# Moving the second word read to ScalarE and the row division to GpSimd in a two-layer graph attention

## The chip, the cores and the metric

The kernel runs on one core of a Trainium2 chip. The metric is the device time of one execution in microseconds (us). Several runs were timed, and one more execution was recorded by the hardware profiler. Engines are named TensorE (PE in the rows), ScalarE (ACT), VectorE (DVE), GpSimd (POOL) and SyncE (SP).

## What is computed

Two layers of graph attention over 8192 nodes with 64 features, each with a normalisation in front and a residual behind. `adj` is an 8192 x 8192 matrix of 0 and 1; `slope` is 0.2 in layer 0 and 0.01 in layer 1.

```python
h = maximum(layernorm(x), 0)
Wh = h @ W
e = leaky_relu((Wh @ a1)[:, None] + (Wh @ a2)[None, :], slope)
attention = softmax(where(adj > 0, e, very_negative), axis=1)
x = x + elu(attention @ Wh)          # once per layer
```

A row of `adj` that is all zero makes its softmax uniform, so such a row gives the mean of `Wh` over all nodes.

## The kernel before

Rows are worked in 64 tiles of 128. The leaky ReLU has two slopes, so the softmax numerator of a pair (i, j) is one product of a factor of i and a factor of j where the sum is positive ("steep"), and another where it is negative ("shallow"). The kernel therefore needs, per tile, a 0/1 matrix of neighbours with a positive sum, and one of those with a negative sum. Each is multiplied on TensorE by prepared values (`steep_values`, `shallow_values`, with a last column for the denominator) into `acc[0]` and `acc[1]`.

For each tile and each of 8 chunks of 1024 columns:

- GpSimd issues a load of the chunk of `adj` (L291), converted on the way to bf16, into one of 16 slots (`load_adj`, layer 0 only). A slot is free once TensorE has packed what was in it.
- VectorE turns it into a 0/1 mask (`masks`, L769, layer 0 only).
- ScalarE computes the sign of threshold against row value (`signs`, L380) into one of 4 slots.
- TensorE packs mask and sign, 16 bits to a word, by small matmuls with powers of two (`pack_chunk`, L552). Chunks 0 to 3 go to `pack[0]` and 4 to 7 to `pack[1]`. The packed mask of layer 0 is kept in `packed` and serves layer 1 too, where only signs are packed.

Then the words of a tile are read from PSUM half by half (`read_words`): in layer 0 ScalarE reads half 0 (L432 the mask words, L434 the sign words), and VectorE half 1 (L813, L817). In layer 1 VectorE reads the sign words of both halves (L817). VectorE splits them into steep and shallow words (`split_words`, L828, L831) and unpacks each into a matrix (`unpack`, L847, eight instructions each). TensorE multiplies (`product`, L565): 64 matmuls steep, then 64 shallow, with the packing of later chunks put between them: during the steep product of tile k chunks 4 to 7 of tile k+1, during the shallow one chunks 0 to 3 of tile k+2.

Behind a product the sums are scaled out of PSUM (`scaled_sums`, L419 and L420 on ScalarE; `shallow_sums`, L858 and L859 on VectorE in layer 1). The `epilogue` of tile k-1 runs on VectorE in its step for tile k: L877 adds the parts to `total`, L883 flags an empty row, L884 and L885 give the reciprocal of the denominator, L886 divides, and L887 adds the mean for an empty row. Each step counts up `epi`. GpSimd's `rows` waits for the last of them and computes min with 0 (L302), max with 0 less 1 (L303), the residual (L308) and, after ScalarE's exponential of the min (`negative_exp`, L439), the output rows (L314). SyncE loads `x_in` and stores `x_out`. In layer 0 GpSimd puts the eight loads of a later tile between the `rows` of two tiles.

Every engine runs its own queue in an order written by hand; semaphores alone tie them together. ScalarE's order in tile k of layer 0 is: sign 4 of tile k+1, the shallow sums of tile k-1, the word read of half 0, signs 5 to 7, signs 0 and 1 of tile k+2, the steep sums of tile k, the exponential of tile k-1, signs 2 and 3 of tile k+2. VectorE's is: unpack shallow, a mask, the epilogue of tile k-1, four masks, the word read of half 1, split, unpack steep, three masks.

Between the layers the rows are loaded again and centred (`centre`, L626 to L628) on VectorE, and normalised; TensorE forms `Wh`, and the thresholds of the new layer are prepared.

## Time and profile before

| | us |
|---|---|
| median of 3 runs | 1462.23 (1461.46 to 1469.04) |
| the profiled execution | 1459.9 |
| its span, first to last instruction | 1458.2 |
| TensorE busy | 1317.0 |
| ScalarE busy | 1265.0 |
| VectorE busy | 1179.5 |
| GpSimd busy | 524.3 |

Layer 0 lies between about 80 and 794 us of the span, layer 1 between about 863 and the end. The stretches 120 to 700 and 880 to 1440 hold nothing but steady tiles of one layer each. A busy time counts overlapping instructions of one engine once, so the mean duration of an instruction can be longer than the distance from its start to the next one's.

### The profile page before, as it was taken

The page shows a single profiled execution, that of the slowest core. Times are in us where ns is not written, and L with a number is a line of the kernel's source. Part 1 is how long each engine was busy: PE and PEld are TensorE (multiplying, and loading weights), DVE is VectorE, ACT ScalarE, POOL GpSimd, SP SyncE. Part 2 cuts the span into 40 slices and gives each one's busy share as a digit, 9 for nine tenths or more (in the row PEclk, how much of TensorE's full clock was granted, in tenths as well). Part 3 has the DMA queues.
Part 4 walks back from the last instruction along what each step waited for, and adds up shares of the span by engine and source line. Part 5 has one row for each costly group of instructions (what it writes and reads, how often), then busy time and mean ns, then how long its engine had stood idle before and what let it go on. Part 6 is the DMA issues. An engine that isn't in the chain of part 4 may idle for free.

```text
span 1458.2 us, 78745 instructions
## 1 busy us (share of the span) xinstructions
PE 1317.0 (90%) x28890; PEld 1307.4 (90%) x28890; DVE 1179.5 (81%) x4199; ACT 1265.0 (87%) x1765; POOL 524.3 (36%) x1028
## 2 busy tenths in 40 slices
PE   0439999999999999999997529999999999999998
PEld 0439999999999999999997429999999999999998
DVE  2787988988989888988997787777777777777776
ACT  0379999899999999999994479999999999999994
POOL 2024565656666656666552001111111111111112
PEclk9859999999999999999999659999999999999999
DMA  9068999999999999999996020000000000000000
GB/s 176 20 165 143 209 197 192 209 200 199 200 200 204 199 200 201 203 199 202 200 199 118 9 118 7 7 7 7 7 7 7 7 7 7 7 7 7 7 7 12
DMA packets 129100, 156.10 MB, mean 107 GB/s; under 512 B 62752, under 2 KB 63008, under 8 KB 128544
## 3 DMA queue, kind: packets, MB, share of 16 engines
q0 software_dynamic: 73728, 134.25, 51.3%
q1 hardware_dynamic: 55328, 21.26, 5.9%
q8 instruction: 28, 0.46, 0.1%
q14 instruction: 16, 0.13, 0.0%
HBM read 285.41 MB, written 4.26 MB: 199 GB/s over the span
## 4 chain that ended last, share of the span: by engine, by line
PE 88%; DVE 4%; issue 1%; ACT 0%; POOL 0%; DVEq 0%; POOLq 0%; ACTq 0%
PE acc_steep L565 34%; PE acc_shallow L565 33%; PE pack L552 20%; PE feat L521 1%; ACT sign L380 0%; DVE late L636 0%; DVE work L847 0%; DVE adj_in L777 0%; DVE adj_in L744 0%; DVE adj_in L742 0%; DVE adj_in L646 0%; DVE adj_in L628 0%; DVE late L626 0%; PE turn L508 0%; DVE total L877 0%
## 5 line engine op out<-in xcount | busy, mean ns | idle before, releaser
L380 ACT ACTIVATE sign<-thresholds,s_row 128x1024 bf16<-128x1024 f32 x1024 | 1084.6, 1143 | 2.5 <-PE pack L552 2.5
L565 PE MATMUL acc_steep<-steep_values,work 128*128 128x130 f16 x8192 | 565.5, 221 | 8.5 <-DVE work L847 6.8
L565 PE MATMUL acc_shallow<-shallow_values,work 128*128 128x130 f16 x8192 | 559.3, 220 | 0.3 <-issue 0.3
L565 PEld LDWEIGHTS acc_steep<-steep_values,work 128*128 128x128 fp8e4 x8192 | 484.2, 98 | 10.5 <-issue 7.7
L565 PEld LDWEIGHTS acc_shallow<-shallow_values,work 128*128 128x128 fp8e4 x8192 | 480.7, 97 | 0.4 <-issue 0.4
L552 PE MATMUL pack<-powers,sign 128*128 128x8 bf16 x8192 | 441.0, 167 | 13.2 <-ACT sign L380 8.9
L552 PEld LDWEIGHTS pack<-powers,sign 128*128 128x128 bf16 x8192 | 386.7, 96 | 13.8 <-issue 13.7
L291 POOL DMA_DIRECT2D adj_in<-in_adj x512 | 289.8, 569 | 181.1 <-PE pack L552 107.4
L302 POOL TENSOR_SCALAR e_mid<-e_mid 128x64 f32<-128x64 f32 x128 | 75.4, 589 | 629.6 <-DVE e_mid L887 629.4
L552 PE MATMUL pack<-powers,adj_in 128*128 128x8 bf16 x4096 | 265.9, 167 | 14.8 <-ACT sign L380 11.9
L552 PEld LDWEIGHTS pack<-powers,adj_in 128*128 128x128 bf16 x4096 | 246.3, 96 | 15.9 <-issue 15.8
L847 DVE TENSOR_SCALAR work<-shallow_words 128x512 uint16<-128x512 uint16 x1024 | 225.7, 292 | 16.6 <-PE acc_shallow L565 16.4
L847 DVE TENSOR_SCALAR work<-steep_words 128x512 uint16<-128x512 uint16 x1024 | 231.7, 295 | 0.0
L769 DVE TENSOR_SCALAR adj_in<-adj_in 128x1024 bf16<-128x1024 bf16 x512 | 200.2, 436 | 20.9 <-DMA adj_in<-in_adj 11.6
L817 DVE TENSOR_SCALAR sign_words<-pack 128x256 uint16<-128x256 f32 x192 | 80.2, 418 | 30.7 <-PE pack L552 30.6
L314 POOL TENSOR_TENSOR x_out<-e_mid 128x64 f32<-128x64 f32 x128 | 58.7, 458 | 84.6 <-ACT e_mid L439 69.9
L858 DVE TENSOR_SCALAR sums<-acc_shallow,scale_c 128x65 f32<-128x65 f32 x64 | 18.3, 286 | 85.7 <-PE acc_shallow L565 85.7
L877 DVE TENSOR_REDUCE total<-sums 128x65 f32<-128x260 f32 x128 | 76.8, 600 | 0.1
L828 DVE TENSOR_TENSOR steep_words<-packed_adj,sign_words 128x512 uint16<-128x512 uint16 x128 | 54.5, 426 | 27.6 <-DVE sign_words L817 26.5
L419 ACT ACTIVATE sums<-acc_shallow,scale_c 128x65 f32<-128x65 f32 x64 | 20.2, 316 | 57.0 <-PE acc_shallow L565 57.0
L303 POOL TENSOR_SCALAR e_mid<-e_mid 128x64 f32<-128x64 f32 x128 | 66.7, 521 | 0.0
L308 POOL TENSOR_TENSOR e_mid<-e_mid,x_in 128x64 f32<-128x64 f32 x128 | 50.8, 397 | 36.1 <-POOL e_mid L303 28.2
(163 smaller groups left out, 678.5 us busy)
## 6 DMA issues: line engine op xcount, KB each, us to landing
adj_in<-in_adj POOLq DMA_DIRECT2D x512, 256.0 KB, 7.2
thresholds<-threshold SPq DMA_DIRECT2D x4, 2048.0 KB, 9.1
x_in<-in_x SPq DMA_DIRECT2D x64, 32.0 KB, 5.3
x_after_layer<-x_out SPq DMA_DIRECT2D x64, 32.0 KB, 4.0
x_in<-x_after_layer SPq DMA_DIRECT2D x64, 32.0 KB, 1.7
out_x<-x_out SPq DMA_DIRECT2D x64, 32.0 KB, 1.5
packed_adj<-in_x SPq DMA_DIRECT2D x2, 512.0 KB, 20.0
adj_in<-x_after_layer SPq DMA_DIRECT2D x2, 512.0 KB, 4.6
```

Of the source, the lines that this page charges most:

```text
L291: pool.dma_start(adj_in[:, slot, :], adj[rows_of_k, c * CHUNK:(c + 1) * CHUNK]).then_inc(adj_loaded[slot], 16)
L302: nc.gpsimd.tensor_scalar(e_mid[:, 1, :], e_mid[:, 0, :], 0.0, None, ALU.min).then_inc(neg_ready, 1)
L303: nc.gpsimd.tensor_scalar(e_mid[:, 3, :], e_mid[:, 0, :], 0.0, -1.0, ALU.max, ALU.add).then_inc(elu_step, 1)
L314: nc.gpsimd.tensor_tensor(x_out[:], e_mid[:, 3, :], e_mid[:, 2, :], ALU.add).then_inc(out_ready, 1)
L380: nc.scalar.activation(sign[:, c % SIGN_SLOTS, :], thresholds[:, c * CHUNK:(c + 1) * CHUNK], ACT.Sign, bias=s_row[:, bass.ds(k, 1)]).then_ ...
L552: mm = pe.matmul(pack[half][:, kind, at * WORDS:(at + 1) * WORDS], tiles[:, slot, b * P:(b + 1) * P], powers[:], start=True, stop=True)
L565: mm = pe.matmul(acc[w][:, 0:values.shape[2] * C1], work[:, w, b, :], values[:, b, :, :].rearrange("p t c -> p (t c)"), start=(b == 0), st ...
L769: nc.vector.tensor_scalar(adj_in[:, slot, :], adj_in[:, slot, :], 0.0, None, ALU.is_gt).then_inc(mask_ready, 1)
L817: nc.vector.tensor_scalar(sign_words[:, half * HW:(half + 1) * HW], pack[half][:, 1, :], float(2 ** BITS - 1), 0.5, ALU.add, ALU.mult).the ...
L828: nc.vector.tensor_tensor(steep_words[:], here, sign_words[:], ALU.bitwise_and).then_inc(split_step, 1)
L847: ins = nc.vector.tensor_scalar(to[:, :, b * WORDS:(b + 1) * WORDS], words, shift, TWO_TWICE, op, ALU.bitwise_and)
L877: ins = nc.vector.tensor_reduce(total[:], sums[:, 0:parts, :].rearrange("p t c -> p c t"), AX.X, ALU.add)
```

## The change

In layer 0 ScalarE reads the words of half 1 as well, between the steep sums and the exponential; VectorE reads none there. In both layers VectorE's epilogue ends with the reciprocal, so `EPI_STEPS` is 3. GpSimd multiplies the mean by the flag of the empty row, multiplies the total by the reciprocal, waits for both on a new semaphore `row_step`, adds them, waits again, and goes on with the min. Before layer 1 VectorE waits for the last `row_step` of layer 0 ahead of an instruction that overwrites `total`.

```diff
-        EPI_STEPS = 5
+        EPI_STEPS = 3
@@ GpSimd, rows
                     pool.wait_ge(epi, EPI_STEPS * (n + 1))
                     pool.nop(nofuse=True)
+                    nc.gpsimd.tensor_scalar(e_mid[:, 3, :], mean_wh[:], e_small[:, 0:1], None, ALU.mult)
+                    nc.gpsimd.tensor_scalar(e_mid[:, 0, :], total[:, 0:F], e_small[:, 2:3], None, ALU.mult
+                                            ).then_inc(row_step, 1)
+                    pool.wait_ge(row_step, 2 * n + 1)
+                    pool.nop(nofuse=True)
+                    nc.gpsimd.tensor_tensor(e_mid[:, 0, :], e_mid[:, 0, :], e_mid[:, 3, :], ALU.add
+                                            ).then_inc(row_step, 1)
+                    pool.wait_ge(row_step, 2 * n + 2)
+                    pool.nop(nofuse=True)
                     nc.gpsimd.tensor_scalar(e_mid[:, 1, :], e_mid[:, 0, :], 0.0, None, ALU.min).then_inc(neg_ready, 1)
@@ ScalarE
-                def read_words(k):
+                def read_words(k, half):
...
-                    act.wait_ge(chunk_packed, k * CHUNKS + HALF_CHUNKS)
+                    act.wait_ge(chunk_packed, k * CHUNKS + (half + 1) * HALF_CHUNKS)
...
-                    nc.scalar.copy(packed[:, bass.ds(k * TW, HW)], pack[0][:, 0, :])
-
-                    nc.scalar.activation(sign_words[:, 0:HW], pack[0][:, 1, :], ACT.Copy,
-                                         bias=float(2 ** BITS - 1) / 2, scale=0.5).then_inc(words_read[0], 1)
+                    nc.scalar.copy(packed[:, bass.ds(k * TW + half * HW, HW)], pack[half][:, 0, :])
+
+                    nc.scalar.activation(sign_words[:, half * HW:(half + 1) * HW], pack[half][:, 1, :], ACT.Copy,
+                                         bias=float(2 ** BITS - 1) / 2, scale=0.5).then_inc(words_read[half], 1)
@@ ScalarE, tile
                         if c == HALF_CHUNKS and next1:
-                            read_words(k + 1)
+                            read_words(k + 1, 0)
...
                     scaled_sums(k, 0, narrow)
+                    if next1:
+                        read_words(k + 1, 1)
                     if not first:
                         negative_exp(k - 1)
@@ ScalarE, ahead of the first tile
                     if c == HALF_CHUNKS + 1:
-                        read_words(0)
+                        read_words(0, 0)
                 for c in range(HALF_CHUNKS):
                     signs(1, c)
+                    if c == 1:
+                        read_words(0, 1)
@@ VectorE, ahead of layer 1
+                if l == 1:
+                    dve.wait_ge(row_step, 2 * TILES)
                 link(nc.vector.tensor_tensor(total[:, 0:F], w_twice, w_twice, ALU.mult))
@@ VectorE, read_words
-                    if l == 0 and half == 0:
+                    if l == 0:
                         return
                     n = l * TILES + k
                     dve.wait_ge(chunk_packed, n * CHUNKS + (half + 1) * HALF_CHUNKS)
-                    if l == 0:
-                        nc.vector.tensor_copy(packed[:, bass.ds(k * TW + half * HW, HW)], pack[half][:, 0, :])
-                    if not (l == 0 and isinstance(k, int) and k == 0):
-                        dve.wait_ge(split_step, 2 * n)
+                    dve.wait_ge(split_step, 2 * n)
@@ VectorE, epilogue
                     then(nc.vector.reciprocal(inv, full))
-                    then(nc.vector.tensor_scalar(e_mid[:, 0, :], total[:, 0:F], inv, None, ALU.mult))
-                    then(nc.vector.scalar_tensor_tensor(e_mid[:, 0, :], mean_wh[:], empty, e_mid[:, 0, :],
-                                                        ALU.mult, ALU.add))
```

## Rows read from the trace of the kernel before

**Rows 1.** The page: busy time and share by engine; one group, with mean ns

```profile
PE 1317.0 (90%) x28890; PEld 1307.4 (90%) x28890; DVE 1179.5 (81%) x4199; ACT 1265.0 (87%) x1765; POOL 524.3 (36%) x1028
...
L380 ACT ACTIVATE sign<-thresholds,s_row 128x1024 bf16<-128x1024 f32 x1024 | 1084.6, 1143 | 2.5 <-PE pack L552 2.5
```

**Rows 2.** Windows: stretch, its length, busy us of PE, PEld, DVE, ACT, POOL, clock

```profile
400.00:700.00 300.00, 299.40 (x7135) 298.58 (x7133) 269.12 (x947) 276.67 (x417) 182.75 (x334) 1.00 1.12 201
...
1100.00:1440.00 340.00, 340.00 (x7188) 340.00 (x7186) 261.89 (x1052) 333.95 (x409) 61.69 (x149) 1.00 0.03 7
```

**Rows 3.** Waits, 120 to 700 us: who for whom, total us, times, longest us

```profile
POOL e_mid L302 <- DVE e_mid L887: 81.3, 49, 8.0
...
ACT sums L419 <- PE acc_shallow L565: 46.6, 53, 1.2
...
POOL adj_in L291 <- PE pack L552: 13.6, 19, 2.6
```

**Rows 4.** Timeline of ScalarE, first layer: start us, us, what [idle before]

```profile
410.49 0.37 ACT L432 CAST packed_adj<-pack 128x256 f32 x1
410.75 0.39 ACT L434 ACTIVATE sign_words<-pack 128x256 uint16<-128x256 f32 x1
411.03 5.30 ACT L380 ACTIVATE sign<-thresholds,s_row 128x1024 bf16<-128x1024 f32 x5
...
416.62 0.25 ACT L439 ACTIVATE e_mid<-e_mid 128x64 f32<-128x64 f32 x1
```

**Rows 5.** Timeline of VectorE, the same tile

```profile
413.19 0.16 DVE L885 RECIPROCAL e_small<-e_small 128x1 f32<-128x1 f32 x1
...
416.70 0.43 DVE L828 TENSOR_TENSOR steep_words<-packed_adj,sign_words 128x512 uint16<-128x512 uint16 x1 [0.23 <-DVE sign_words L817]
...
419.35 1.09 DVE L769 TENSOR_SCALAR adj_in<-adj_in 128x1024 bf16<-128x1024 bf16 x3
```

**Rows 6.** The chain of work that ended last, the same tile

```profile
420.51 0.38 PE pack L552 x16
```

**Rows 7.** Timelines of ScalarE, GpSimd, VectorE and TensorE, one tile of layer 1

```profile
1213.60 0.25 ACT L439 ACTIVATE e_mid<-e_mid 128x64 f32<-128x64 f32 x1
...
1212.98 0.37 POOL L302 TENSOR_SCALAR e_mid<-e_mid 128x64 f32<-128x64 f32 x1 [7.00 <-DVE e_mid L887]
...
1213.98 0.43 POOL L308 TENSOR_TENSOR e_mid<-e_mid,x_in 128x64 f32<-128x64 f32 x1 [0.23 <-POOL e_mid L303]
...
1212.05 0.16 DVE L885 RECIPROCAL e_small<-e_small 128x1 f32<-128x1 f32 x1
...
1212.54 0.28 DVE L887 SCALAR_TENSOR_TENSOR e_mid<-mean_wh,e_small,e_mid 128x64 f32<-128x64 f32 x1
...
1214.26 0.43 DVE L831 TENSOR_TENSOR shallow_words<-packed_adj,steep_words 128x512 uint16<-128x512 uint16 x1
...
1216.18 0.34 PE L552 MATMUL pack<-powers,sign 128*128 128x8 bf16 x8
```

**Rows 8.** Timelines of ScalarE and VectorE at the start of layer 0

```profile
95.83 6.34 ACT L380 ACTIVATE sign<-thresholds,s_row 128x1024 bf16<-128x1024 f32 x6
...
99.62 0.42 DVE L828 TENSOR_TENSOR steep_words<-packed_adj,sign_words 128x512 uint16<-128x512 uint16 x1
```

**Rows 9.** Timeline of VectorE at the turn between the layers

```profile
794.41 1.22 DVE L626 TENSOR_REDUCE late<-adj_in 128x16 f32<-128x1024 f32 x1 [4.31 <-issue]
...
801.63 1.75 DVE L626 TENSOR_REDUCE late<-adj_in 128x24 f32<-128x1536 f32 x1 [0.24 <-DVE e_mid L887]
```

**Rows 10.** Timelines of ScalarE and GpSimd at the end of the kernel

```profile
1454.61 0.26 ACT L439 ACTIVATE e_mid<-e_mid 128x64 f32<-128x64 f32 x1 [5.81 <-POOL e_mid L302]
...
1454.21 0.37 POOL L302 TENSOR_SCALAR e_mid<-e_mid 128x64 f32<-128x64 f32 x1 [4.22 <-DVE e_mid L887]
...
1455.20 0.32 POOL L308 TENSOR_TENSOR e_mid<-e_mid,x_in 128x64 f32<-128x64 f32 x1 [0.23 <-POOL e_mid L303]
```

**Rows 11.** Instructions grouped by line, 120 to 700 us: busy us, mean ns

```profile
L302 POOL TENSOR_SCALAR e_mid<-e_mid 128x64 f32<-128x64 f32 x54 | 44.6, 825 | 81.5 <-DVE e_mid L887 81.3
```

More of the change, by code:

```diff
@@ L156, in two_layer_graph_attention @@
         elu_step = sem("elu_step")
+        row_step = sem("row_step")
         norm_ready = sem("norm_ready")
```

## The prediction

> **What bounds the kernel now.** I read the page's busy shares first. TensorE is busy 90% of the span, ScalarE 87%, VectorE 81% [rows 1]. An average over unlike stages decides nothing, so the windows came next: in the steady part of the first layer TensorE is busy 299.4 us of 300, in that of the second 340.0 of 340, both at granted clock 1.00 [rows 2]. So in both layers TensorE sets the pace, and VectorE time that is freed cannot shorten a tile by more than the 0.6 us in 300 that TensorE still idles. The question is only what TensorE will have to wait for afterwards. That depends on the second-busiest engine and on GpSimd, so I read the waits of the first layer [rows 3], then the timelines of one tile of each layer [rows 4 to 7], then the start, the turn between the layers, and the end, where no TensorE work covers anything [rows 8 to 10], and the grouped instructions for one mean [rows 11].
>
> In the first layer ScalarE waits 46.6 us in 53 tiles, 0.88 us a tile, for the shallow product [rows 3]. That is real slack, taken once a tile. GpSimd waits for the division (L887), 81.3 us in 49 tiles with one of 8.0 in it, so about (81.3 - 8.0) / 48 = 1.5 us a tile [rows 3]. In the second layer ScalarE is busy 333.95 of 340 us, 409 instructions at 11 a tile being 37 tiles, so it idles (340 - 333.95) / 37 = 0.16 us a tile [rows 2]. There ScalarE could not take more work, but the change gives it none in that layer; it only makes the argument of its `negative_exp` later.
>
> **Part 1: ScalarE reads the second half (first layer).** Per tile VectorE loses L813 and L817 and ScalarE gains a copy and a scaled copy of the same shape as L432 and L434. From the start of L432 to the next sign is 411.03 - 410.49 = 0.54 us [rows 4]. They go between `scaled_sums(k, 0)` and `negative_exp(k - 1)`, and lie inside the 0.88 us that ScalarE waits: cost 0, with 0.34 us left. Without that cover it would be 0.54 x 62 = 33 us.
>
> Queued behind them on ScalarE are the exponential and the signs. Signs come 0.54 us later for the rest of the tile, until the wait for the shallow product sets ScalarE's phase again.
>
> VectorE's `split_words` now waits for ScalarE. The reads start where the exponential starts now, 416.62, and end 0.26 + 0.39 later, 417.27 [rows 4]. With 0 to 0.23 us for the signal (VectorE's own step from L817 to L828 shows 0.23) the split begins at 417.27 to 417.50 instead of 416.70 [rows 5], 0.57 to 0.80 us late. What is late next is the steep unpack and the mask behind it: the first of three masks that took 1.09 us together began at 419.35 and took some 0.43 us (a third, and an estimated 0.07 of overlap), ended at 419.78, and would end at 420.35 to 420.58 [rows 5]. TensorE packs that chunk (the fourth, at the end of the shallow product) at 420.51 [rows 6]. So it is between 0.16 early and 0.07 late, and a late pack in one tile gives the next tile the same credit, since ScalarE's phase is set before that pack. Bounds 0 and 0.07 x 62 = 4 us; I take 1 us, as most of the interval is on the early side.
>
> At the start nothing covers. VectorE's split of tile 0 began at 99.62. ScalarE now reads after four of the six signs that begin at 95.83, spaced (6.34 - 1.14) / 5 = 1.04 us: 95.83 + 4.16 = 99.99, plus 0.65 for the reads, plus 0 to 0.23: 100.64 to 100.87 [rows 1, 8]. TensorE's first product waits for it: **+1.1 us**.
>
> **Part 2: GpSimd divides (both layers).** VectorE loses L886 and L887. GpSimd gains two multiplies by a per-row factor and an add, each pair with a semaphore between, ahead of the min (L302). No row shows a GpSimd multiply by a factor from memory. From below it is the min of the same 128x64 shape, 0.37 us; from above the same min beside VectorE's masks, 825 ns [rows 7, 11]. In the second layer the chain runs where VectorE reads PSUM (L817), so I take 0.37 there. A GpSimd add is 0.32 us alone, 0.43 beside VectorE, and a step from one to the next across a semaphore leaves 0.22 to 0.23 [rows 7, 10].
>
> Second layer, one tile [rows 7]. The reciprocal ends at 1212.05 + 0.16 = 1212.21. GpSimd sees VectorE's result 0.16 us after it (L887 ended 1212.82, L302 began 1212.98), so it begins at 1212.37. Two multiplies 0.74, gap 0.23, add 0.32, gap 0.22: the min begins at 1213.88 instead of 1212.98, **0.90 us later**, and ends at 1214.25. ScalarE starts the exponential 0.03 us after such an end (1454.58, 1454.61) [rows 10]: 1214.28 instead of 1213.60. The min is now the last thing there; ScalarE waits about 0.7 us, and with 0.16 us of idle it does not get that back. It runs shifted by a constant phase instead. What is late next is the sign behind it: begins 0.14 later (0.25 less the 0.11 by which neighbours overlap, rows 4), takes 1.143 us [rows 1], ends at 1215.56, and with up to 0.23 us for the signal is there at 1215.79. TensorE packs that chunk at 1216.18 [rows 7]: **0.39 us to spare**. Cost in the second layer: 0, for as long as the chain is no more than 0.39 us longer than that. Without the cover, every 0.1 us costs 62 x 0.1 = 6 us.
>
> First layer. The reciprocal of that tile ended at 413.19 + 0.16 = 413.35 [rows 5], GpSimd begins at 413.51. Beside VectorE's masks, at 825 ns for each one-input operation, 2 x 0.825 + 0.23 + 0.43 + 0.22 + 0.825 = 3.36, the min ends at 416.87; the exponential's new place is 416.62 + 0.54 = 417.16 [rows 4]. Covered by 0.29 us even at that price. GpSimd's queue behind it: x_out follows the exponential, so it and the eight adjacency loads of L291 go 0.54 us later; GpSimd's wait of 1.5 us for VectorE shrinks by 0.54 and by the 0.62 that its first operation comes sooner, leaving about 0.4 us a tile. The loads stay at one set per tile, only later in phase; the masks that they feed have VectorE's new idle time before the split in front of them. GpSimd is also held now and then for up to 2.6 us ahead of a load (13.6 us in 19 waits, put down to TensorE's pack) [rows 3]. With 0.4 us of room that delay now reaches the exponential about five times: bounds 0 and 5 x (2.6 - 0.4 - 0.29) = 10 us; the signs' own lead takes most of it, I take 1 us. SP's x_in load waits for the second elu_step, 0.9 us later in a tile of 9 or 10.7 us: nothing.
>
> At the turn VectorE's own chain is the path [rows 9]: without L886 and L887 the epilogue of tile 62 ends 0.6 us sooner ahead of L626 at 794.41, and that of tile 63 0.7 us sooner ahead of L626 at 801.63. The new wait on row_step ends about 1.1 us after the reciprocal, far ahead of the work that it guards, behind a centring of more than 3 us. **-1.3 us** if the 4.31 us of unexplained idle ahead of 794.41 stays as it is. At the end of the kernel the 0.90 us of chain are bare: **+0.9 us**.
>
> **Sum.** +1.1 + 1 + 0 + 1 - 1.3 + 0.9 = +2.7, say +3 us on the profiled execution's 1459.9 (span 1458.2). The median of the runs is 1462.2, 2.3 us above that execution; 1462.2 + 3 = **1465**. With the bounds 0 to 4, 0 to 10, and 0 to -1.3 it lies between 1463 and 1478; I stay near the low end, since the bounds of 4 and 10 suppose the worst in every tile. A measurement here tells a change from none at about 0.5%, 7 us.
>
> **A rule that speaks against it.** GpSimd's min takes 825 ns [rows 11] beside the masks and 0.37 us elsewhere, so the two engines do disturb each other. The Trainium skill (SBUF — State Buffer, "Who interferes with whom") says that GpSimd and VectorE share a pair of ports under an exclusive lock, and that a VectorE instruction with two SBUF inputs holds off a GpSimd one that reads SBUF until it is finished. By that rule the new min, beginning beside L828, would lose 0.38 us up to the start of L831 at 1214.26, or more; by the row of L308, which ran into L831 from 1213.98 in 0.43 us, it loses 0.11 against 0.32 alone [rows 7, 10].
>
> **The rivals.**
> - *Slower: the chain misses the sign in the second layer.* Both multiplies cost what L302 costs in the first layer. Then it is 2 x (0.825 - 0.37) = 0.91 longer, 0.52 us past the spare 0.39, a tile: 62 x 0.52 = 32 us. It decides from 0.39 us upward; half-way through that stretch is +16 us: about **1481**, from 1465 to 1497. For it: a factor from memory is in no row. Against: that 825 comes beside masks, which the second layer has none of. Chance 0.12.
> - *Slower: the new min is held until both of VectorE's word operations (L828, L831) are through.* Then it begins at 1214.69 and ends at 1215.06 [rows 7]; exponential 1215.09, sign there at 1215.09 + 0.14 + 1.14 + 0.23 = 1216.60, 0.42 late x 62 = 26: **1491**. Against: L308 in the same place. This is the lock of the Trainium skill's page in its full form; the trace so far agrees only in that there is a disturbance. Chance 0.05.
> - *Slower: the mask of the fourth chunk is late in the first layer.* If split and unpack are lengthened by GpSimd's later work by another 0.15 us, the mask is 0.2 us late, 62 x 0.2 = 12: **1477**. Chance 0.08.
> - *Faster: VectorE was on the path.* TensorE idles 0.6 us in 300, so the first layer's 680 us give 1.4 at most, the second nothing; the turn gives 1.3, and 4.3 if its idle stretch goes too: 1462 - 7 = **1455**. Against: that stretch has no cause in the change. Chance 0.03.
> - *No change*, the sum above, own range 1459 to 1471: chance 0.72.
>
> **Numbers.** The predicted time is 1465. The range reaches down to 1458 for run-to-run scatter and up to 1481, the middle of the first rival; left out are its upper half (0.06), the lock (0.05), the faster case (0.03). Faster by over 0.5%: 0.03; slower: 0.12 + 0.05 + 0.08 less the cheap part of the first = 0.23; within: 0.74.
>
> **What the profile after would show.** TensorE still at 299 of 300 and 340 of 340 in the two steady windows; ScalarE's wait for the shallow product down from 0.88 to about 0.34 us a tile; GpSimd's wait for VectorE down to about 0.4; in the second layer the exponential waiting for GpSimd about 0.7 us after the sums, with no TensorE wait on signs behind it. Wrong, if TensorE's pack waits for signs or masks in every tile, or if the new GpSimd multiplies take 0.6 us or more in the second layer.

## The result: 0.8% slower, and the profile after

| | us | ratio to before |
|---|---|---|
| before, median of 4 runs | 1462.97 (1461.46 to 1469.04) | |
| after, median of 4 runs | 1475.46 (1473.58 to 1476.57) | 1.0076 (1.0045 to 1.0107) |
| profiled execution after | 1473.58, span 1471.8 | |

The chain of waits of each trace, cut at TensorE's own landmarks, shows where the 13.6 us of span went. Layer 0 runs from the first steep product of its tile 0 to the shallow product of its tile 62, the turn from there to the first steep product of layer 1, and layer 1 from there to its last shallow product. Differences are to before.

| stage, us | before | after | difference | forecast |
|---|---|---|---|---|
| start | 102.27 | 103.51 | +1.24 | +1.1 |
| layer 0 | 680.63 | 689.97 | +9.34 | +2 |
| turn | 86.64 | 84.80 | -1.84 | -1.3 |
| layer 1 | 578.24 | 582.19 | +3.95 | 0 |
| end | 10.42 | 11.33 | +0.91 | +0.9 |

Two stages went as forecast to a fraction of a microsecond, the turn to 0.5, and both layers were missed. First the page, its busy times by engine [rows 1]:

```profile
PE 1324.4 (90%) x28890; PEld 1309.6 (89%) x28890; DVE 1067.3 (73%) x3815; ACT 1300.5 (88%) x1893; POOL 695.4 (47%) x1412
```

VectorE gave up 112 us and GpSimd took on 171 us. The two steady windows, with the columns of [rows 2]:

```profile
400.00:700.00 300.00, 296.57 (x7022) 294.03 (x7020) 225.66 (x824) 288.05 (x467) 219.52 (x412) 1.00 1.11 198
1100.00:1440.00 340.00, 339.70 (x7130) 338.57 (x7127) 246.32 (x966) 331.44 (x409) 104.78 (x259) 1.00 0.03 7
```

TensorE is still the bound, at the same granted clock of 1.00, but in layer 0 it now idles 3.4 us of 300 instead of 0.6. The forecast wanted 299 here. The waits from 120 to 700 us [rows 3] say for what:

```profile
DVE steep_words L841 <- ACT sign_words L444: 74.4, 51, 2.5
DVE adj_in L785 <- DMA adj_in<-in_adj: 54.0, 75, 2.0
POOL e_mid L303 <- DVE e_small L898: 30.3, 43, 7.6
...
POOL adj_in L292 <- PE pack L566: 24.3, 59, 2.6
ACT sums L429 <- PE acc_shallow L579: 21.0, 47, 1.1
...
PE acc_steep L579 <- issue: 5.4, 25, 0.2
```

ScalarE's slack was spent as planned: its wait for the shallow product is 21.0 / 47 = 0.45 us a tile. VectorE's split now waits for ScalarE. TensorE, however, waits for no engine in these rows. Its idle time is 25 gaps of 0.2 us put down to "issue", that is, to nothing these rows show. Where they lie is seen in the chain of waits of one pass of TensorE's two-tile loop (start, us, what):

```profile
404.20 0.48 PE pack L566 x16
404.68 0.21 issue
404.89 1.10 PE acc_steep L579 x16
...
415.34 0.38 PE pack L566 x16
415.72 0.96 PE acc_steep L579 x16
...
426.53 0.24 issue
426.77 1.10 PE acc_steep L579 x16
```

The loop's body is two tiles, and the gap stands at every second tile only: at the step from the end of the body back to its beginning. In the middle of the body (415.34) the same hand-over from shallow to steep has no gap and a pack of 0.38. At the same place before, the gap is 0.04, but the first steep group takes 1.10 us here too, and 0.95 in the middle of the body, so some of the step back shows in the kernel before as well:

```profile
442.44 0.04 issue
442.49 1.10 PE acc_steep L565 x16
```

Next VectorE in that tile, answering to [rows 5]:

```profile
401.19 0.43 DVE L841 TENSOR_TENSOR steep_words<-packed_adj,sign_words 128x512 uint16<-128x512 uint16 x1 [0.56 <-ACT sign_words L444]
...
403.62 1.09 DVE L785 TENSOR_SCALAR adj_in<-adj_in 128x1024 bf16<-128x1024 bf16 x3
```

The first of these three masks is that of the fourth chunk. It ends near 403.62 + 0.43 = 404.05. In the chain TensorE's pack of that chunk begins at 404.20, which would be 0.15 us later, but a piece of the chain begins where the modelled end of the matmul before it lies. TensorE's weight loads (PEld) have starts of their own. The shallow group, the pack behind it and the first steep weights, after:

```profile
403.09 0.94 PEld L579 LDWEIGHTS acc_shallow<-shallow_values,work 128*128 128x128 fp8e4 x16
404.11 0.10 PEld L566 LDWEIGHTS pack<-powers,adj_in 128*128 128x128 bf16 x1
...
404.87 0.19 PEld L579 LDWEIGHTS acc_steep<-steep_values,work 128*128 128x128 fp8e4 x3 [0.28 <-issue]
```

The same before, in the tile of [rows 5, 6]:

```profile
419.39 0.94 PEld L565 LDWEIGHTS acc_shallow<-shallow_values,work 128*128 128x128 fp8e4 x16
420.29 0.10 PEld L552 LDWEIGHTS pack<-powers,adj_in 128*128 128x128 bf16 x1
...
420.90 0.36 PEld L565 LDWEIGHTS acc_steep<-steep_values,work 128*128 128x128 fp8e4 x6
```

Before, the pack starts 0.90 us behind the shallow group's start, and the mask had ended at 419.78, 0.51 us ahead of it. After, it is 1.02 us, and the pack starts 0.06 us behind the mask's end: the mask holds TensorE, by 0.12 us. From the pack to the steep weights it is then 0.76 us instead of 0.61. The sequencer, which takes TensorE's instructions in order, has rows that the waits don't list. After, its wait ahead of that pack, then the first instruction of the step back to the loop's beginning and the last one ahead of the steep weights (one instruction a row: ns shortest, middle, longest; us of the first start and the last):

```profile
L560 PEldq EVENT_SEMAPHORE  x1: 887/887/887, 403.2 to 403.2; - x1
```
```profile
L600 PEldq ALU_OP  x1: 32/32/32, 404.2 to 404.2; - x1
```
```profile
L576 PEldq EVENT_SEMAPHORE  x1: 51/51/51, 404.8 to 404.8; - x1
```

The sequencer stands 0.89 us in the wait, until 0.04 after the mask's end. The step back takes it 0.63 us, from 404.21 to 404.84, and the steep weights load 0.03 us later. Before, the step takes the same 0.63 us, but it begins 0.10 us ahead of the pack's first matmul, and after 0.07 behind it. In the median of 28 passes the pack is 0.13 us late and the step costs 0.17 us more than before: 0.30 a pass, 9 us in the loop's 30 passes.

In layer 1 the first steep group of every second tile is long, in the chain of waits after, and again not in the tile between:

```profile
1201.09 1.09 PE acc_steep L579 x16
...
1210.31 0.96 PE acc_steep L579 x16
...
1219.41 1.10 PE acc_steep L579 x16
```

Before, no such group stood there: the one at 1208.57 took 0.96 us. One tile of layer 1 on VectorE, GpSimd, ScalarE and TensorE after, answering to [rows 7]:

```profile
1213.74 0.16 DVE L898 RECIPROCAL e_small<-e_small 128x1 f32<-128x1 f32 x1
...
1215.55 0.42 DVE L841 TENSOR_TENSOR steep_words<-packed_adj,sign_words 128x512 uint16<-128x512 uint16 x1 [0.23 <-DVE sign_words L830]
...
1214.08 0.45 POOL L303 TENSOR_SCALAR e_mid<-mean_wh,e_small 128x64 f32<-128x64 f32 x1 [5.79 <-DVE e_small L898]
...
1215.58 0.61 POOL L312 TENSOR_SCALAR e_mid<-e_mid 128x64 f32<-128x64 f32 x1 [0.17 <-POOL e_mid L308]
...
1216.23 0.26 ACT L449 ACTIVATE e_mid<-e_mid 128x64 f32<-128x64 f32 x1 [0.45 <-POOL e_mid L312]
1216.39 3.23 ACT L390 ACTIVATE sign<-thresholds,s_row 128x1024 bf16<-128x1024 f32 x3
...
1217.92 0.34 PE L566 MATMUL pack<-powers,sign 128*128 128x8 bf16 x8
```

From the reciprocal's end (1213.90) to the min (1215.58) it is 1.68 us; 1.67 had been forecast. The sign behind the exponential ends at 1216.39 + 1.14 = 1217.53, again ahead of its pack (by 0.39), and the next, 1.04 later, at 1218.57, some 0.5 ahead of the last pack of the body. The packs are on time here, no row names an engine that makes TensorE wait, and the layer is 3.95 us longer. What is later is the sequencer's step back: it begins at 1218.74, behind that last sign, 0.31 us ahead of the pack's first matmul, where before it began 0.56 ahead. In the median the first steep matmul follows the pack's first by 0.36 us at the loop's end, and by 0.20 in the middle of the body and in all tiles before. The grouped instructions of GpSimd, layer 0 first, then layer 1 [rows 11]:

```profile
L303 POOL TENSOR_SCALAR e_mid<-mean_wh,e_small 128x64 f32<-128x64 f32 x53 | 53.1, 1003 | 30.8 <-DVE e_small L898 30.3
```
```profile
L312 POOL TENSOR_SCALAR e_mid<-e_mid 128x64 f32<-128x64 f32 x61 | 30.3, 498 | 10.1 <-POOL e_mid L308 10.1
L303 POOL TENSOR_SCALAR e_mid<-mean_wh,e_small 128x64 f32<-128x64 f32 x61 | 27.5, 451 | 411.9 <-DVE e_small L898 411.9
```

### The profile page after: what moved, and what is told of

It is laid out like the page before. It is cut to its first block, busy times and chain, and to the rows that moved or that the text cites. A ratio compares the mean times of both kernels' runs of the same rounds, so it can differ in the third digit from the quotient of the medians.

```text
span 1471.8 us, 78896 instructions
## 1 busy us (share of the span) xinstructions
PE 1324.4 (90%) x28890; PEld 1309.6 (89%) x28890; DVE 1067.3 (73%) x3815; ACT 1300.5 (88%) x1893; POOL 695.4 (47%) x1412
## 4 chain that ended last, share of the span: by engine, by line
PE 87%; DVE 3%; issue 2%; ACT 1%; POOL 0%; DVEq 0%; POOLq 0%; ACTq 0%
PE acc_steep L579 34%; PE acc_shallow L579 33%; PE pack L566 20%; PE feat L535 1%; ACT sign L390 0%; DVE late L640 0%; DVE late L650 0%; DVE work L860 0%; DVE adj_in L793 0%; DVE adj_in L760 0%; DVE adj_in L758 0%; DVE adj_in L660 0%; PE turn L522 0%; DVE adj_in L642 0%; DVE total L890 0%
## 5 line engine op out<-in xcount | busy, mean ns | idle before, releaser
L292 POOL DMA_DIRECT2D adj_in<-in_adj x512 | 297.9, 585 | 175.5 <-PE pack L566 121.9
L303 POOL TENSOR_SCALAR e_mid<-mean_wh,e_small 128x64 f32<-128x64 f32 x128 | 90.9, 710 | 473.4 <-DVE e_small L898 472.9
L860 DVE TENSOR_SCALAR work<-steep_words 128x512 uint16<-128x512 uint16 x1024 | 240.5, 304 | 0.0
L841 DVE TENSOR_TENSOR steep_words<-packed_adj,sign_words 128x512 uint16<-128x512 uint16 x128 | 55.1, 431 | 111.5 <-ACT sign_words L444 96.9
L830 DVE TENSOR_SCALAR sign_words<-pack 128x256 uint16<-128x256 f32 x128 | 53.9, 421 | 72.3 <-PE pack L566 72.2
L324 POOL TENSOR_TENSOR x_out<-e_mid 128x64 f32<-128x64 f32 x128 | 50.2, 392 | 48.4 <-ACT e_mid L449 32.1
L312 POOL TENSOR_SCALAR e_mid<-e_mid 128x64 f32<-128x64 f32 x128 | 59.2, 462 | 21.4 <-POOL e_mid L308 21.4
L313 POOL TENSOR_SCALAR e_mid<-e_mid 128x64 f32<-128x64 f32 x128 | 64.2, 501 | 0.0
L318 POOL TENSOR_TENSOR e_mid<-e_mid,x_in 128x64 f32<-128x64 f32 x128 | 44.8, 350 | 36.2 <-POOL e_mid L313 28.5
```

The source lines that it names most:

```text
L292: pool.dma_start(adj_in[:, slot, :], adj[rows_of_k, c * CHUNK:(c + 1) * CHUNK]).then_inc(adj_loaded[slot], 16)
L303: nc.gpsimd.tensor_scalar(e_mid[:, 3, :], mean_wh[:], e_small[:, 0:1], None, ALU.mult)
L312: nc.gpsimd.tensor_scalar(e_mid[:, 1, :], e_mid[:, 0, :], 0.0, None, ALU.min).then_inc(neg_ready, 1)
L313: nc.gpsimd.tensor_scalar(e_mid[:, 3, :], e_mid[:, 0, :], 0.0, -1.0, ALU.max, ALU.add).then_inc(elu_step, 1)
L830: nc.vector.tensor_scalar(sign_words[:, half * HW:(half + 1) * HW], pack[half][:, 1, :], float(2 ** BITS - 1), 0.5, ALU.add, ALU.mult).the ...
L841: nc.vector.tensor_tensor(steep_words[:], here, sign_words[:], ALU.bitwise_and).then_inc(split_step, 1)
```

## The experiments

All numbers of a stage are from the one profiled execution of that kernel; layer 0 may differ by an estimated 2 us between executions, since exp_later, whose edit does not touch it, has 691.90 beside 689.97. The profiled execution of the kernel before was a fast one: 1459.9 us, while the medians of its runs here are 1462.97 to 1464.26. vector_reads and mask_first were profiled some 2 us above their medians. So a difference of one stage to before can be several us too large, and where the medians say less, they count. Ratios are to the runs of the kernel before that were taken with it.

| kernel | layer 0 | layer 1 | span | median, us | ratio (95%) |
|---|---|---|---|---|---|
| before | 680.63 | 578.24 | 1458.2 | | |
| after | 689.97 | 582.19 | 1471.8 | 1475.46 | 1.0076 (1.0045 to 1.0107) |
| vector_reads | 687.70 | 583.23 | 1470.8 | 1470.44 | 1.0047 (1.0031 to 1.0063) |
| vector_divides | 689.78 | 578.73 | 1470.4 | 1472.01 | 1.0058 (1.0042 to 1.0075) |
| mask_first | 687.83 | 582.88 | 1471.4 | 1470.63 | 1.0049 (1.0032 to 1.0065) |
| exp_later | 691.90 | 577.56 | 1469.3 | 1471.00 | 1.0056 (1.0039 to 1.0073) |
| before_mask_first | 686.80 | 578.34 | 1464.6 | 1468.19 | 1.0037 (1.0019 to 1.0056) |
| one_load_ahead | 679.82 | 581.83 | 1460.9 | 1464.47 | 1.0002 (0.9993 to 1.0012) |
| mask_between | 681.44 | 577.56 | 1459.1 | 1460.65 | 0.9986 (0.9971 to 1.0001) |
| before_mask_between | 682.29 | 577.54 | 1460.0 | 1461.19 | 0.9977 (0.9966 to 0.9988) |
| division_with_room | 680.97 | 577.68 | 1459.2 | 1461.03 | 0.9981 (0.9971 to 0.9992) |

**vector_divides: the first part alone.** The division goes back to VectorE, the words stay with ScalarE.

```diff
-        EPI_STEPS = 3
+        EPI_STEPS = 5
-                    nc.gpsimd.tensor_scalar(e_mid[:, 3, :], mean_wh[:], e_small[:, 0:1], None, ALU.mult)
...
+                    then(nc.vector.tensor_scalar(e_mid[:, 0, :], total[:, 0:F], inv, None, ALU.mult))
```

> The changed kernel with part 2 undone: VectorE divides and adds the mean again; ScalarE still reads both halves in layer 0. Theory A: layer 0 keeps its 9.3 us and the start its 1.2, layer 1 loses nothing, turn and end are as before: 10 us over the kernel before, about 1473. Theory B: only the start's 1.2 us stay, about 1464.

Layer 1 is back at 578.73, so its loss belongs to GpSimd's division. Layer 0 keeps the whole loss, +9.15, with the same gaps in the waits from 120 to 700 us:

```profile
PE acc_steep L570 <- issue: 5.7, 25, 0.2
```

**vector_reads: the second part alone.** VectorE reads half 1 again, GpSimd still divides.

```diff
-                    if next1:
-                        read_words(k + 1, 1)
...
-                    if l == 0:
+                    if l == 0 and half == 0:
                         return
```

> The changed kernel with part 1 undone: VectorE reads the second half of the words in layer 0 again; GpSimd still divides. Theory A (edge of the loop): TensorE's loop covers two tiles, and at its end the last chunk's mask (layer 0) or sign (layer 1) now arrives only just in time, so that TensorE's queue has no lead left and the step back to the loop's start shows as a gap of 0.2 to 0.5 us. In layer 0 ScalarE's read makes the mask late, in layer 1 GpSimd's chain makes the sign late. Of the 13.6 us lost, 9.3 (layer 0) and 1.2 (start) go, 4.0 in layer 1 stays: about 3 us over the kernel before, 1466. Theory B (GpSimd): its added work delays the adjacency loads and disturbs VectorE, which costs the 9.3 us in layer 0: about 1474.

Layer 0 is not back: +7.07 in the profiles. It loses in another way. The 25 small gaps are gone (6 are left, 1.2 us in all), and TensorE waits seldom and long:

```profile
DVE adj_in L781 <- DMA adj_in<-in_adj: 48.6, 67, 2.5
...
PE pack L562 <- issue: 6.1, 8, 1.2
```

Before, VectorE's masks waited for their loads 9.4 us in 18 places; now 48.6 in 67. One of the eight long gaps followed back, on GpSimd, then VectorE, then the chain:

```profile
374.92 0.53 POOL L292 DMA_DIRECT2D adj_in<-in_adj  x1 [2.35 <-PE pack L562]
```
```profile
389.92 0.43 DVE L781 TENSOR_SCALAR adj_in<-adj_in 128x1024 bf16<-128x1024 bf16 x1 [2.13 <-DMA adj_in<-in_adj]
...
395.09 1.09 DVE L781 TENSOR_SCALAR adj_in<-adj_in 128x1024 bf16<-128x1024 bf16 x3
```
```profile
394.39 1.21 issue
395.60 0.54 PE pack L562 x16
```

GpSimd is held 2.35 us ahead of a load, the set of loads slips, a mask waits 2.13 us, the split and the unpack behind it slip, and the mask of the fourth chunk (395.09) comes after TensorE wants it. The medians give this loss less: the whole kernel is 1470.44 - 1463.09 = 7.4 us over the kernel before, and its other stages are 5.5 of that in the profile, which leaves 2. So the second part alone costs layer 0 an estimated 2 to 7 us, and the first alone what both cost together. They delay the same mask, and the losses do not add.

**one_load_ahead: is it the loads?** As vector_reads, but one of a tile's eight loads is issued ahead of GpSimd's rows, so that the division delays seven.

```diff
+                    load_adj(2 * j + 5, 1, 0, 1)
                     rows(2 * j + 1)
-                    load_adj(2 * j + 5, 1)
+                    load_adj(2 * j + 5, 1, 1, CHUNKS)
```

> The run vector_reads (part 2 alone, layer 0 687.7 us, eight TensorE waits of 6.1 us in all) with one of a tile's eight adjacency loads issued ahead of GpSimd's division instead of behind x_out, in the time in which GpSimd waits for VectorE. SyncE's load of x_in is not moved. If GpSimd's late loads are what part 2 costs, the masks wait less for loads (48.6 us before) and layer 0 falls to 682 to 685, total 1465. If not, 687 or more, total 1470.

```profile
DVE adj_in L788 <- DMA adj_in<-in_adj: 9.8, 18, 1.0
```

The waits of the masks are those of before, and so is layer 0, 679.82. This shows the cause of the second part's loss in layer 0: the loads come late behind the division. Layer 1 keeps its loss (581.83), and the median is level with before.

**mask_first: give the mask its lead by moving it up.** All four masks of tile k+2 go ahead of split and unpack.

```diff
-                        masks(k + 2, side, 0, 1, 2)
+                        masks(k + 2, side, 0, 1, 2, 3)
...
-                    if next2:
-                        masks(k + 2, side, 3)
```

> The changed kernel with VectorE's mask of the fourth chunk put ahead of the word split, into VectorE's idle time, instead of behind the unpack. Theory A: the mask is there early, the gap at the end of TensorE's loop in layer 0 goes, 9.3 us, and perhaps the 0.19 us at each of 31 loop ends that the kernel before shows too: 1460 to 1466. Theory B: the load of that chunk is late, the mask holds up the split, 1475 to 1480.

It missed: 687.83. The gaps at the loop's end are gone, but the moved mask now waits for its own load (102.3 us in 125 places) and holds up the split behind it:

```profile
DVE adj_in L785 <- DMA adj_in<-in_adj: 102.3, 125, 3.0
...
PE acc_steep L579 <- DVE work L860: 4.7, 10, 1.0
```

**before_mask_first: the same move in the kernel before.** The edit is that of mask_first.

> The kernel before with the mask of the fourth chunk ahead of the word read and the split, and nothing of the change. TensorE loses 0.19 us at each of 31 loop ends of layer 0 in the kernel before. If that is the late mask, 6 us go: 1457. If the mask waits there for its load and so holds up the split and the steep matrix, it is the same or slower: 1463 to 1470.

Layer 0 is 686.80 here as well, with 4.5 us of TensorE's waits for the steep matrix in 7 places. The move is bad by itself, so mask_first says nothing against the mask's lead as the cause.

**exp_later: the lead in layer 1.** ScalarE's exponential goes behind the two signs that follow it, in layer 1 alone.

```diff
-                    if not first:
+                    if not first and l == 0:
                         negative_exp(k - 1)
                     if next2:
                         for c in range(2, HALF_CHUNKS):
                             signs(k + 2, c)
+                    if not first and l == 1:
+                        negative_exp(k - 1)
```

> The changed kernel with ScalarE's exponential in layer 1 put behind the two signs that now wait behind it. Theory A: the sign of the last chunk no longer waits for GpSimd's chain, layer 1 gets its 4.0 us back: about 1471. Theory B (the unpack of VectorE beside GpSimd, 0.3 us longer, holds TensorE at the start of the loop in layer 1): no change, 1475.

Layer 1 is 577.56, its whole loss recovered, and the long groups at the loop's end are gone. GpSimd's chain is as long as in after; only the signs are no longer behind it. Layer 0 is untouched by the edit (691.90).

**mask_between: mask and exponential both placed by their leads.** As exp_later, with the mask of the fourth chunk between split and unpack, where its load has had time and the unpack no longer delays it.

```diff
                         split_words(k + 1)
-                        unpack(k + 1, 0)
                     if next2:
                         masks(k + 2, side, 3)
+                    if next1:
+                        unpack(k + 1, 0)
```

> The changed kernel with the exponential of layer 1 behind the two signs (as in exp_later) and, in layer 0, VectorE's mask of the fourth chunk between the split and the unpack: 1.7 us earlier than with the change, the steep matrix 0.36 us later. If the late mask at the end of TensorE's loop is what part 1 costs, layer 0 falls from 689.97 us to between 681 and 684, the total to 1462 to 1466. If the load is what is late, as mask_first suggested, layer 0 stays at 688 or more, total 1471.

Layer 0 is 681.44, against 691.90 with exp_later. The gap at the loop's end is down to what it was before, in the chain of waits:

```profile
422.25 0.09 issue
422.34 1.10 PE acc_steep L581 x16
```

The pack at the loop's end is on time again, and its distance to the first steep matmul is that of the kernel before in the median (0.59 us, 0.76 with the change). It does not fall further: the mask is now 1.6 us ahead of the pack's first matmul instead of 0.6, and 0.18 us a pass more than in the middle of the body still shows, as before. Both parts of the change are in this kernel in full and cost nothing measurable.

**before_mask_between and division_with_room: do the placements beat the kernel before?** The first is before with that one mask moved. The second is one_load_ahead with the mask between and the exponential later.

> The kernel before with the same move of the mask, between split and unpack, and nothing of the change. If the 0.19 us at 31 loop ends of layer 0 is the mask's, layer 0 falls from 680.6 us to about 675, total 1457 to 1459. If the steep matrix or the load takes its place, it stays: 1463.

> Part 2 alone (GpSimd divides, VectorE reads its half as before) with the three remedies that the runs point to: one load ahead of the division, the mask of the fourth chunk between split and unpack, and in layer 1 the exponential behind the two signs. If the causes are the ones named, layer 0 is at 677 to 680 us, layer 1 at 577.6, turn 85.3, end 11.3: a span of 1454 to 1457 and a time 0.2 to 0.5% below the kernel before. If a cause is missing, layer 0 or layer 1 stays over the kernel before, and the time is the same or longer.

Both medians are about 0.2% under before, with intervals that end below 1. That is 3 us. The profiled spans (1460.0 and 1459.2 against 1458.2) can't show it, since the profiled execution of before is itself some 4 us under the medians, so where these come from stays open. In neither did layer 0 fall as expected (682.29 for 675, 680.97 for 677 to 680): the 0.18 us a pass that the kernel before loses at the loop's end is not the mask's. Neither kernel is evidence for the change itself: the version without it does as well.

**four_tiles: half as many loop ends.** After, with a TensorE loop of four tiles.

```diff
-                    with pe.Fori(0, (TILES - 4) // 2) as j:
+                    with pe.Fori(0, (TILES - 4) // 4) as j:
...
+                        tile(4 * j + 3, 1, narrow)
+                        tile(4 * j + 4, 0, narrow)
```

> The changed kernel with four tiles in each pass of TensorE's loop instead of two; the other engines' loops as they were. If what is lost is the step back to the loop's start that TensorE's queue can no longer hide, half of the ends are gone: in layer 0 (689.97 us with the change, 680.63 before) about 5 us come back, in layer 1 (582.19 against 578.24) about 2: 1468. If a late mask, sign or matrix holds TensorE by itself, it does so in a tile without a loop's end as well: no change, 1475.

In layer 1 it did what a loss at loop ends must do: 580.68, so 582.19 - 580.68 = 1.5 of the 3.95 us came back with half the loop ends gone. The long first groups of 1.10 now stand four tiles apart, at 1234.89 and 1271.40.

Layer 0 went the other way: the median is 1708.52, ratio 1.1674 (1.1647 to 1.1701). The page's queue of instruction fetches (packets, MB), and TensorE's waits from 120 to 700 us:

```profile
q8 instruction: 176, 2.88, 0.7%
```
```profile
PE acc_steep L579 <- issue: 64.1, 17, 7.5
```

Before and after moved 28 packets and 0.46 MB. Between 150 and 760 us, all of it layer 0, the trace with four tiles has 103 instruction packets, about ten a pass, and that with two has none; in the steady part of layer 1 there are next to none. Four tiles of layer 0 are a body that is fetched anew in every pass; four tiles of layer 1 are not.

**sooner_vector_reads and sooner_all: four of the eight loads ahead of the output rows.** The first starts from vector_reads, the second from after with the edits of mask_first and exp_later.

```diff
                     nc.gpsimd.tensor_tensor(e_mid[:, 3, :], e_mid[:, 3, :], x_in[:], ALU.add).then_inc(elu_step, 1)
+                    if loads:
+                        load_adj(*loads, 0, 4)
...
+                    if loads:
+                        load_adj(*loads, 4, 8)
```

> The run vector_reads (part 2 alone, layer 0 687.7 us) with the adjacency loads sooner: in layer 0 GpSimd issues four of a tile's eight loads ahead of x_out instead of behind it. If part 2 costs layer 0 its 7 us because GpSimd comes late to the loads and the masks wait for them, layer 0 comes back to about 681 us, total 1464. If it is the disturbance of VectorE's operations by GpSimd's, nothing changes: 1470.

> The whole change with the three remedies together: four loads ahead of x_out, the mask of the fourth chunk ahead of the split, and in layer 1 the exponential behind the two signs. If the causes are late loads, the late mask and the late sign, layer 0 goes to 681 us or below and layer 1 to 577.6: 1458 to 1462. If not, it stays near the sum of what exp_later alone gave: 1471.

Both failed by their own design: 1619.28 and 1587.47 us, ratios 1.1074 (1.1055 to 1.1092) and 1.0854 (1.0819 to 1.0889). SyncE loads a tile's `x_in` behind the store of the tile before, which now comes four loads later, and GpSimd's residual waits for it:

```profile
POOL e_mid L318 <- DMA x_in<-in_x: 138.4, 43, 4.2
```

They say nothing on the cause. one_load_ahead moves one load and leaves the output rows where they were.

## Why the prediction was wrong in its likeliest case

"No change, 1465" had the chance 0.72; the kernel became 0.8% slower, 1475.46. The time lies in the range, but that range reached so far for other reasons, above all the first rival, which did not happen.

- **Start, turn, end: right.** +1.24, -1.84 and +0.91 against +1.1, -1.3 and +0.9. That the start fits so closely has luck in it: vector_reads, where ScalarE does not read half 1, starts 1.18 us later than before as well. Over all fourteen profiles the seven kernels in which ScalarE reads both halves start 1.0 us later than the other seven, in the mean. The idle stretch ahead of the first centring stayed (4.32 us against 4.31 [rows 9]).
- **ScalarE's slack: right.** Its wait fell from 0.88 to 0.45 us a tile; 0.34 was forecast. GpSimd's wait for VectorE, without the one of 7.6, is (30.3 - 7.6) / 42 = 0.54; 0.4 was forecast.
- **The mask of the fourth chunk in layer 0: held against the wrong mark, and a term missing.** The step that failed is "between 0.16 early and 0.07 late". The 420.51 of [rows 6] is the chain's start of the pack, at a modelled end; the pack's first weight load stands at 420.29. Against that the forecast's own 420.35 to 420.58 is 0.06 to 0.29 late, and "most of the interval is on the early side", so 1 us, falls. Measured, the pack came 0.13 late at each loop end: 30 x 0.13 = 4 us. The other 30 x 0.17 = 5 us were in no term: the step back to the loop's beginning starts later when the last pack of the body does. vector_divides measured +9.15 for both. mask_between, which gives the mask its lead back, takes both away and so shows the cause.
- **GpSimd's holds in layer 0: taken at 1 us in bounds of 0 to 10.** By itself this part cost 7.07 in the profiles and some 2 by the medians (vector_reads). The delay did not go through the exponential, as the step supposed, but through the loads behind the division (one_load_ahead). "The loads stay at one set per tile, only later in phase" was the sentence that failed: the masks' idle time did not cover the phase.
- **Layer 1: the chain sized rightly, "0.39 us to spare" wrong.** The chain was 1.68 us for 1.67; the multiplies took 0.451 and 0.442 us for 0.37, the min 0.498 in the mean. The exponential waited, as forecast, and the sign still came ahead of the pack. But the sign that was forecast is that of the third chunk. The one of the last chunk follows 1.04 us later, and it lets the sequencer reach the step back only when 0.16 us of it shows. Over 30 passes that is 4.7 us; the profiles with the loss have layer 1 at 581.83 to 583.23, those without it at 577.54 to 578.73 (four_tiles and the sooner runs aside), 4.6 apart in the mean. exp_later shows it.
- **The mark to watch for in layer 1 was too weak.** "No TensorE wait on signs behind it" was true of the rows of waits, and the time was lost all the same, in rows that name no engine.

The rivals. The first (the chain misses the sign) asked for 0.39 us more of chain and did not happen. The third (the mask of the fourth chunk, 1477, chance 0.08) named the right place and nearly the right size; the lateness to the pack itself that it thought of is 4 of the 9 us, the step back at the loop's end the rest. The faster case had VectorE on the path: with 112 us less work on it, no stage but the turn became shorter. The second, the min held until L828 and L831 are through, is refuted. In the tile shown the min began at 1215.58 beside L841 and ended at 1216.19, while L844 (the old L831) ran until 1216.42. It took 0.61 us instead of 0.37. The Trainium skill (SBUF — State Buffer, "Who interferes with whom") calls the port pair that the two engines share an exclusive lock, and says that a VectorE instruction with two SBUF inputs contends over it with a GpSimd one that reads SBUF. Were GpSimd held for the whole of L841, the min would have ended at 1215.97 + 0.37 = 1216.34, an estimate. The trace agrees that the two disturb each other, and its 1216.19 is less than a full block.

Open: what holds GpSimd for up to 2.6 us ahead of a load now and then. The rows, and with them the prediction, put it down to TensorE's pack (24.3 us in 59 places after, 13.6 in 19 before), but for these long holds the trace speaks against that. They stand at the same loads in before and after, the 114th and every 98th behind it, five in layer 0, and TensorE had packed what was in the slot 6.9 us or more before the hold began. Open too is why 0.18 us of the step back shows in layer 0 however early the mask is.

## What to carry to other kernels

Spare time ahead of the bounding engine is not all free. Before you price a delay at nothing, look where that engine's loop ends, and whether the data of the last step of its body comes early enough for its sequencer to run ahead past that point; place such data first. Take the moment at which data is wanted from the start of an instruction that needs it, not from a modelled end in the chain of waits. When a cheap operation is moved to an engine that also issues loads, price the loads behind it, and check that the transfer one tile later still lands before it is wanted. When two parts of a change cost much less together than the sum of what each costs alone, look for one shared deadline that each of them misses.

## What the runs showed of the hardware

- The step back in TensorE's instruction loop takes the sequencer 0.61 to 0.63 us in the median, in before and after alike; what shows of it depends on when the sequencer has the last data of the body. In layer 1 nothing showed with the last sign 1.39 us ahead of its pack (before), and 0.16 us with it 0.48 ahead (after). In layer 0 0.18 us showed with the mask 0.6 us ahead (before) or 1.6 ahead (mask_between), and 0.35 us when the pack waited for the mask (after).
- A longer loop body can cost far more than it saves: with four tiles in it, the kernel fetched 2.88 MB of instructions instead of 0.46, and TensorE stood still up to 7.5 us at a time in layer 0. The Trainium skill (Runtime: NRT & Kernel Launch, "Instruction fetch mechanics") gives TensorE room for 2048 instructions, refilled in 16 KiB blocks, and says that a jump back to what has left it fetches again. By that page, as an estimate, four tiles of layer 0 (4 x 256 matmuls, each with a weight load) are 2048 instructions, which with the waits is more than fits, while four tiles of layer 1 (4 x 192) are 1536 and fit. The trace agrees: 2.88 MB in 176 packets is 16 KB each, and only layer 0 became longer.
- One multiply on GpSimd by a per-row factor, 128x64 in f32, took 451 ns in layer 1 and 1003 ns in layer 0, beside VectorE's masks.
- GpSimd stood 2.35 to 3.1 us ahead of the 114th load of a chunk of `adj` and of every 98th behind it, five times in layer 0, in all kernels here but the two sooner ones.
